# Causal mask of the diagonal score blocks: by TensorE on the scores, in place of GpSimd on the exponentials

## What was changed

For a diagonal tile each head's score matmul leaves its accumulation open. Two more bf16 matmuls of 64 rows, of 128 and of 64 columns, add -1e30 to the scores above the diagonal; their constant `later` is made once at the start. GpSimd's selections go, and the value matmuls wait for the exponentials instead.

```diff
@@ unit (GpSimd)
-                for m, (c, j) in enumerate(groups):
-                    if j >= CT * c:
-                        pool.wait_ge(prob_ready, BANKS + NE * u + through[m])
-                        apart(pool, passed)
-                        now = prob[:, GH * m % PROBS:GH * m % PROBS + GH, 0:P]
-                        pool.affine_select(now, now, [[0, GH], [1, P]], ALU.is_ge, 0.0, base=0, channel_multiplier=-1).then_inc(masked, 1)
@@ VectorE, once
+                nc.vector.tensor_tensor(later[rows, HALF:], cst[rows, C_BEFORE + HALF * r:C_BEFORE + HALF * (r + 1)],
+                                        cst[rows, C_ID + HALF * r:C_ID + HALF * (r + 1)], ALU.add).then_inc(later_marked, 1)
+                dve.wait_ge(later_marked, r + 1)
+                nc.vector.tensor_scalar(later[rows, HALF:], later[rows, HALF:], -NEG, NEG, ALU.mult, ALU.add).then_inc(consts_ready, 1)
@@ score_tile (TensorE)
                 for at, h in enumerate(heads):
                     done = nc.tensor.matmul(bank[:, at * n:(at + 1) * n], k6[g][half, h // 2, j * P:(j + 1) * P],
-                                            q6[g][half, h // 2, (c + 1) * CH - n:(c + 1) * CH], start=True, stop=True)
+                                            q6[g][half, h // 2, (c + 1) * CH - n:(c + 1) * CH], start=True, stop=j < CT * c)
+                    if j >= CT * c:
+                        nc.tensor.matmul(bank[:, at * n:at * n + P], pick[rows, 1, :], later[rows, :], start=False, stop=False)
+                        done = nc.tensor.matmul(bank[:, at * n:at * n + HALF], pick[rows, 0, :], later[rows, HALF:],
+                                                start=False, stop=True)
                 done.then_inc(scores, 1)
@@ add_values (TensorE)
-                if j >= CT * c:
-                    pe.wait_ge(masked, NM * u + masked_before[m + 1])
-                else:
-                    pe.wait_ge(prob_ready, BANKS + NE * u + through[m])
+                pe.wait_ge(prob_ready, BANKS + NE * u + through[m])
```

More of the change, by code:

```diff
@@ L438, in attend @@
         causal = sb("causal", [P, P], BF16)
+        later = sb("later", [P, P], BF16)
         ps_top = [ps(f"ps_top{n}", [P, CH]) for n in range(BANKS)]
@@ L456, in attend @@
         prob_ready = sem("prob_ready")
-        masked = sem("masked")
+        later_marked = sem("later_marked")
         prob_used = sem("prob_used")
@@ L466, in attend @@
         xs_cleared = sem("xs_cleared")
-        FILLS = 1 + 1 + 1 + 6
+        FILLS = 1 + 1 + 1 + 6 + 3
         CLEAR = HALVES * STEPS * CT // UNITS
@@ L485, in attend @@
         last_key = [(CT if c == 0 else CT * c) - 1 for c in range(CPB)]
-        masked_before = [sum(j >= CT * c for c, j in groups[:m]) for m in range(NG + 1)]
-        NM = masked_before[-1]
         RING = PROBS // GH
@@ L565, in _ @@
             pool.memset(causal[:, HALF:], NEG).then_inc(consts_ready, 1)
+            pool.memset(later[:, 0:HALF], NEG).then_inc(consts_ready, 1)
             pool.memset(zeros[:, :, :], 0.0).then_inc(zeros_ready, 1)
@@ L757, in score_tile @@
                 pe.wait_ge(prob_ready, NE * u + k + 1)
+                rows = slice(HALF * (heads[0] % 2), HALF * (heads[0] % 2) + HALF)
                 for at, h in enumerate(heads):
                     done = nc.tensor.matmul(bank[:, at * n:(at + 1) * n], k6[g][half, h // 2, j * P:(j + 1) * P],
-                                            q6[g][half, h // 2, (c + 1) * CH - n:(c + 1) * CH], start=True, stop=True)
+                                            q6[g][half, h // 2, (c + 1) * CH - n:(c + 1) * CH], start=True, stop=j < CT * c)
[3 more added lines that the diff above has]
+                                                start=False, stop=True)
                 done.then_inc(scores, 1)
```

## The computation

```python
k = layernorm(x @ Wk.T by head) * scale      # q likewise, v without layernorm
dot = einsum('bihd,bjhd->bhij', q, k)
causal = triu(ones((T, T), dtype=bool), k=1)
dot = where(causal, -inf, dot)
att = softmax(dot, axis=-1)
out = einsum('bhij,bjhd->bihd', att, v)
x = layernorm(x + out @ Wo.T + bo)
...                                           # mixture of experts, layernorm
```

## Where the time went without the edit

| | |
|---|---|
| median of 3 runs | 1433.28 us (1433.25 to 1434.74) |
| the profiled execution, its time and span | 1437.69 us, span 1435.9 us |
| PE, PEld, DVE, ACT, POOL busy | 990.4, 607.1, 905.3, 729.9, 665.9 us |
| value matmuls (L775), first and last start | 145.3 and 615.6 us |
| row maxima (L659) | 512 of 650 ns |
| exponentials (L618) | 512 of 582 ns |
| selections (L589) | 128 of 634 ns, 79.7 us busy |

### Profiler output for the unedited kernel

How to read it: one execution, slowest core, us unless ns; L and a number is a source line. 1 busy time by engine, 2 the same in 40 slices (tenths; PEclk the granted TensorE clock), 3 DMA queues, 4 the chain that set the end, 5 groups by cost and what they waited for, 6 DMA issues and landing times. The chain is left out here.

```text
span 1435.9 us, 29175 instructions
## 1 busy us (share of the span) xinstructions
PE 990.4 (69%) x8308; PEld 607.1 (42%) x8308; DVE 905.3 (63%) x2595; ACT 729.9 (51%) x1495; POOL 665.9 (46%) x741
## 2 busy tenths in 40 slices
PE   6619999999999999865460613999989888810000
PEld 3313344334443343244350512888878776710000
DVE  1759787878888887047689961444437666554544
ACT  4611676667776766642130312888868676620000
POOL 5010222222222222122277777777657777357775
PEclk9955999999999999777575755999999999965555
DMA  3782243335433442212393813999999989742221
GB/s 123 238 249 60 66 135 100 101 112 163 126 101 101 131 138 79 75 45 58 68 248 82 209 54 105 297 300 299 296 265 293 260 239 253 218 115 66 64 68 48
DMA packets 291799, 217.17 MB, mean 151 GB/s; under 512 B 63012, under 2 KB 264456, under 8 KB 291720
## 3 DMA queue, kind: packets, MB, share of 16 engines
q1 hardware_dynamic: 263432, 136.48, 34.5%
q0 software_dynamic: 28288, 79.73, 18.4%
HBM read 96.33 MB, written 119.54 MB: 150 GB/s over the span
## 5 line engine op out<-in xcount | busy, mean ns | idle before, releaser
L659 DVE TENSOR_REDUCE top<-ps_top 128x1 f32<-128x512 f32 (+1 forms) x512 | 302.2, 650 | 63.7 <-PE ps_top L742 39.1
L618 ACT ACTIVATE prob<-ps_s 128x512 f32<-128x512 f32 (+1 forms) x512 | 257.0, 582 | 114.8 <-PE ps_s L759 72.7
L1515 DVE TENSOR_SCALAR w_st<-w_all 128x192 f32 x640 | 140.7, 281 | 182.7 <-PE ps_d L1597 133.6
L742 PE MATMUL ps_top<-k,q 56*128 56x512 bf16 (+3 forms) x768 | 222.3, 353 | 34.4 <-DVE causal L710 28.6
L759 PE MATMUL ps_s<-q,k 56*128 56x512 bf16 (+3 forms) x768 | 195.6, 343 | 12.6 <-ACT prob L618 5.3
L1597 PE MATMUL ps_d<-w_st,hT 128*128 128x128 f32 x1280 | 189.9, 292 | 0.0
L775 PE MATMUL ps_o<-prob,v_now 128*32 128x512 f32 (+3 forms) x1536 | 177.1, 536 | 4.8 <-ACT prob L618 3.8
L1597 PEld LDWEIGHTS ps_d<-w_st,hT 128*128 128x128 f32 x1280 | 158.9, 195 | 28.4 <-issue 28.4
L589 POOL TENSOR_SCALAR_AFFINE_SELECT prob<-prob 128x512 f32<-128x512 f32 x128 | 79.7, 634 | 192.1 <-ACT prob L618 141.8
L1478 POOL DMA_INDIRECT first_rows<-expert_out,idx_out x128 | 130.0, 1016 | 53.5 <-issue 40.5
L1222 POOL DMA_INDIRECT expert_in<-x_tok,idx_in x128 | 126.5, 989 | 55.1 <-issue 41.5
(11 more groups left out here) (190 smaller groups left out, 1438.8 us busy)
## 6 DMA issues: line engine op xcount, KB each, us to landing
expert_in<-zeros POOLq DMA_DIRECT2D x16, 2560.0 KB, 13.4
xg<-expert_in SPq DMA_DIRECT2D x160, 256.0 KB
expert_out<-y SPq DMA_DIRECT2D x160, 256.0 KB
o_tok<-L_ffn_w_down SPq DMA_DIRECT2D x32, 320.0 KB
q<-q_split SPq DMA_DIRECT2D x32, 224.0 KB
k<-k_split SPq DMA_DIRECT2D x32, 224.0 KB
o_tok<-L_ffn_w_gate SPq DMA_DIRECT2D x16, 320.0 KB
expert_in<-x_tok,idx_in POOLq DMA_INDIRECT x256
```

Of the source, the lines that this page charges most:

```text
L618: act.activation(prob[:, slot + heads[0], 0:n], ps_s[(NE * u + k) % BANKS][:, 0:n], ACT.Exp).then_inc(prob_ready, 1)
L659: nc.vector.reduce_max(top[:, heads[0], cols[0]:cols[0] + 1], scored, AX.X).then_inc(top_taken, 1)
L742: done = nc.tensor.matmul(bank[:, end - w:end], q6[g][half, h // 2, i * P:(i + 1) * P], k6[g][half, h // 2, j0:j0 + w], start=True, stop=n ...
L1515: done = nc.vector.tensor_scalar(w_st[s][:, a, :], w_all[:, bass.ds(e, 1), :].rearrange("p o w -> p (o w)"), 1.0, None, ALU.mult)
```

## Measured

The kernel now needs 0.82% more time.

The changed kernel takes 1447.36 us (median of 8 runs, 1444.47 to 1453.49), the kernel before beside it 1435.2 us (8 runs, 1431.0 to 1441.53). The ratio is 1.0082, 95% interval 1.0061 to 1.0103: some 12 us slower, between 9 and 15. The profiled execution after has a span of 1446.5 us, against 1435.9.

A forecast was written before the change was run, and what follows sets the result against it. TensorE, the fullest engine in attention (54.51 us of 57), was taken as the bound: 46 us of pairs less 25 hidden is 21, less 1 for the selections, hence about +20 us and 1454 us, between 1438 and 1478.

The forecast's parts named there:

- slower as the likely side: Whole kernel: chances of 0.82 for slower, 0.08 for the same and 0.10 for faster.
- Removing the selections: Attention: value matmuls come five tiles after their scores, TensorE idled only 0.9 us for a selection; removal brings about 1 us.
- the way that was named to end faster: Attention: nearly all pairs fall into waits, probability ring freed earlier, closing some 10 us of TensorE idle; 1423 us, faster 0.10.
- A pair was to take 0.09 us of TensorE: Attention, 32 head blocks a unit: 0.06 plus about 0.03 us a pair, 2.9 us a unit, 46 us if none hidden.
- Somewhat over half of that was to hide in gaps left by other engines: TensorE in attention: pairs in gaps, as when VectorE holds a block for a free bank, are free; 25 of 46 us hidden.

## Afterwards

### Why the prediction held, and where its steps were off

The change adds two small matmuls, a pair, for each of the 32 head blocks on the diagonal in a unit. The main cause: the pairs are real work for TensorE, which carries the attention stage, and cost 1.28 us in each unit at full clock (28.80 to 30.08 us). The loss stays at 12 us (1435.2 to 1447.36, ratio 1.0061 to 1.0103) because the same pairs keep TensorE's clock from falling to half at the start of most units, which cost about 1.5 us each time. The prediction had 1454 us in a range of 1438 to 1478 and slower as the likely side. The time lies in the range; one step of the sum was missing altogether.

- Removing the selections was to bring about 1 us, because they were hidden. It held within the noise. With the selections taken out and no pairs put in, the kernel took 1436.68 us beside 1436.8, ratio 0.9958 to 1.0011, and a unit stayed at 28.8 or 30.3 us. TensorE's idle time put down to the selections had been only 0.9 us, and it was the right row to trust. The same run answers the way that was named to end faster: the shorter path from exponential to value matmul shortened no unit.
- A pair was to take 0.09 us of TensorE, 2.9 us a unit, 46 us in all. It was near, and a little high: with every pair issued twice, the second one added 2.60 us a unit, 81 ns a pair, 42 us for 512. The Trainium skill (TensorE: Matmul & The Clock Gate, section Back-to-back issue gap) gives an isolated matmul at the full clock its columns over 2.4 GHz plus 2.5 ns, by which 128 and 64 columns make an estimated 85 ns; the 81 ns measured here lie 4 ns below it.
- Somewhat over half of that was to hide in gaps left by other engines. It was about half: 1.28 us of 2.60 a unit shows. Pairs in the first half of a unit show 0.49 us of their part and pairs in the second half 0.80. Some 20 us (16 times 1.28) remain to be paid, as the prediction had them. Its rows showed that such gaps exist but not how many, so the size was a guess that came out well.
- What the prediction left out is the clock. In the kernel before, TensorE starts 11 matmuls in the 3 us around the start of a unit, as its weight loads wait some 1 us each for VectorE and for ScalarE to free banks, and then its granted clock falls to half (0.51 of 2.4 GHz) for between 3 and 4 us; this happened in 9 of 14 units and made them 30.3 us long in place of 28.8. With the pairs it starts 22 there, and the clock fell in 1 of 14 units. That gave 11.5 us back over the 14 units. It is shown by moving the pairs: half of them, put where the clock used to fall, left 2 falls in 14 units and the kernel took 1441.11 us; as many, put in the other half of the unit, left 10 falls and it took 1452.94 us. The Trainium skill (same page, section What's actually happening) says of TensorE that "the default state is throttled, and activity releases the throttle"; the trace agrees in that the clock read 1.00 in 13 of the 14 units whose sparse stretch the pairs filled. The sign of it lay in the trace of the kernel before: the 57 us that the prediction read showed a granted clock of 1.00, and the 57 us ahead of them showed 0.94.
- The prediction also left out the new constants. They delay attention by 2.27 us, since TensorE waits for all of them before its first block, 1.68 us of it in one small VectorE instruction.

So two omissions of opposite sign, one of them large, bring 20 us down to the 12 that were measured. That the time came within 7 us of the 1454 us forecast is in part luck: the clock, which was left out, gave back about half of what the pairs cost, and not more. Without the falls of the clock in the kernel before, by this sum the change would have cost some 11 us more.

What stays open: why the clock stayed up in 5 of the 14 units of the kernel before, whose work is the same (in the kernel without any mask, too, one unit with the same 11 matmuls in 3 us kept its clock at 1.00), so the sparse stretch goes ahead of a fall but does not always bring one. Moving the pairs also changed the length of a unit (29.29 and 29.60 us), and no run changed that length alone. Open, too, are the parts of the profiled difference outside the 14 units and the constants: 2.07 us ahead of the constants, 1.16 us up to the first unit's mark, -3.96 us in the last unit and 2.66 us behind attention. Of these, the first and the last lie in code that the change does not touch: over the six profiled kernels the first constant began anywhere from 98.37 to 102.50 us, and the part behind attention took 819.7 to 827.3 us. The last unit with the end of attention took 43.3 to 47.9 us, at a mean granted clock of 0.78 to 0.92, in no order with the pairs.

### What to carry to other kernels

Before work is moved onto the engine that carries a stage, split the cost into what it issues, what finds a gap and what it does to the clock: issuing the added work a second time shows the first of these (here 2.60 us a unit), and, at the same granted clock, the difference between the first and the second time shows how much was hidden. Look at the granted clock in windows of a few microseconds, unit by unit, and not as a mean over the stage; here 0.96 over 14 units stood for nine with a stretch of 3 to 4 us at half speed and five with none. Taking work off an engine that nobody waits for brought nothing here: without GpSimd's 128 selections, 79.7 us of its time, the kernel took 1436.68 us beside 1436.8.

### What was unexpected in the hardware

- More work on TensorE made a loop shorter: with 16 pairs a unit in the stretch where the clock used to fall, 14 units took 413.2 us in place of 416.3, in one profiled execution of each. The whole kernel was no faster (1441.11 us beside 1436.8).
- A fall of the clock came after a stretch in which TensorE counts as busy 2.61 us of 3, with 11 matmuls started; this high busy share did not keep the clock up.
- The second of two alike VectorE instructions (64 partitions x 64 elements, bf16 to bf16, multiply and add) took 1.68 us where the first took 0.27, in each of the four kernels that hold them (1.68 to 1.69 us). In all four it ends within 0.03 us of the end of a GpSimd instruction that issues a transfer and that began 0.27 us before it (in the changed kernel 107.27 and 107.30 us). It looks as if it waited for GpSimd; no run moved either, so this is not shown.
